# Counting the edges of a graph in windows of 12 destinations instead of 25, with a loop for what falls outside

### What is the reference?

```python
xn = _layernorm(x, axis=-1)
agg = jax.ops.segment_sum(xn[src], dst, num_segments=1250)
cnt = jax.ops.segment_sum(jnp.ones(40000), dst, num_segments=1250)
agg = agg / jnp.maximum(cnt, 1.0)[:, None]
h = xn @ w_self.T + agg @ w_neigh.T + bias
```

### What was edited?

A sub-block's tile k is compared with 12 destinations instead of 25, beginning at 0, 0, 2, 6, 10, 13, 13 and 13 for k from 0 to 7. Both comparisons become one operation, the two key operations too. The eight matmuls have 120 columns and each adds into its part of the same 250. VectorE works out which blocks have an edge outside its window; such a block goes through the loop (with the full 25) from its first round on, which replaces its sum and count. The key and value matmuls between the sub-blocks move ahead. Cut to its core:

```diff
-EXTRA = NBLK * (ROUNDS - 1)
+EXTRA = NBLK * ROUNDS
+WIN = 12
+WK = WIN * TILES
+STEP, BACK = 4, 6
+WS_OF = [min(max(STEP * k - BACK, 0), SUB - WIN) for k in range(CH)]
-KEY_AT = {3: 9}
-VAL_AT = {1: 4, 5: 5, 10: 6, 16: 7, 22: 8, 28: 9}
+KEY_AT = {1: 9}
+VAL_AT = {0: 4, 1: 5, 2: 6, 3: 7, 4: 8, 12: 9}
...
             def keys(g, k0):
-                v.tensor_tensor(srel[g % KRING], srcP[:, bass.ds(k0, CH)], kbase[:, 0:1].to_broadcast([P, CH]), ALU.add)
-                v.tensor_tensor(krel[g % KRING], keyT[:, bass.ds(k0, CH)], kbase[:, g:g + 1].to_broadcast([P, CH]),
-                                ALU.subtract).then_inc(S["key_rdy"], 1)
+                v.tensor_tensor(kr[g % KRING], KS[:, :, bass.ds(k0, CH)], wbase[:, g], ALU.subtract).then_inc(S["key_rdy"], 1)
+
+            def windows(g):
+                every = [P, CH, 128, 2]
+                return v.tensor_tensor(ohw[g % RING], iotaP.unsqueeze(1).to_broadcast(every),
+                                       kr[g % KRING].rearrange("p k (a b) -> p (k a) b", b=2).unsqueeze(2).to_broadcast(every), ALU.is_equal)
...
+            def outside():
+                w, lo, hi = (scr[0:80, o:o + 4 * NSUB].rearrange("p (b q) -> p b q", b=NSUB) for o in (2700, 2900, 3100))
+                tnum4 = scr[0:80, 1188:1192]
+                dve.wait_ge(S["vi_bc"], 1)
+                link(v.tensor_scalar(tnum4, tnum, float(STEP), -float(BACK), ALU.mult, ALU.add))
+                v.tensor_tensor(lo, tmin.unsqueeze(1).to_broadcast([80, NSUB, 4]), at, ALU.subtract)
+                v.tensor_tensor(hi, tmax.unsqueeze(1).to_broadcast([80, NSUB, 4]), at, ALU.subtract)
+                link(v.tensor_tensor(w, tnum4.unsqueeze(1).to_broadcast([80, NSUB, 4]),
+                                     ps[4][0:80, 128:128 + NSUB].unsqueeze(2).to_broadcast([80, NSUB, 4]), ALU.subtract))
+                link(v.tensor_scalar(w, w, 0.0, float(SUB - WIN), ALU.max, ALU.min))
+                v.scalar_tensor_tensor(out=lo, in0=lo, scalar=0.0, in1=w, op0=ALU.max, op1=ALU.is_lt)
+                link(v.scalar_tensor_tensor(out=hi, in0=hi, scalar=float(SUB - 1), in1=w, op0=ALU.min, op1=ALU.subtract))
+                link(v.scalar_tensor_tensor(out=hi, in0=hi, scalar=float(WIN - 1), in1=lo, op0=ALU.is_gt, op1=ALU.max))
+                link(v.tensor_tensor(hi, hi, meets, ALU.mult))
+                v.tensor_reduce(scr[0:80, 2460:2460 + NSUB], hi, AX.X, ALU.max).then_inc(S["vi_red"], 1)
...
                 dve.wait_ge(S["key_rdy"], g + 1)
-                onehots(g, g % KRING).then_inc(S["oh_rdy"], 1)
+                windows(g).then_inc(S["oh_rdy"], 1)
                 if g == 0:
+                    key_sum(7)
+                    outside()
+                if g == 1:
+                    dve.wait_ge(S["ex_row"], 1)
+                    outside_rows()
+                    key_sum(8)
+                if g == 2:
                     dve.wait_ge(S["ex_col"], 1)
-                    v.tensor_copy(scr[0:NBLK, 2632:2633], ps[4][0:NBLK, 0:1]).then_inc(S["ex_col"], 1)
-                    key_sum(7)
-                if g == 1:
+                    v.tensor_copy(scr[0:NBLK, 2632:2634], ps[4][0:NBLK, 0:2]).then_inc(S["ex_col"], 1)
+                if g == 3:
                     extras_masks()
-                if g == 2:
-                    key_sum(8)
-                if g == 3:
+                if g == 4:
                     extras_table()
...
+            def count_windows(q, h, z):
+                for k in range(CH):
+                    o = h * KEYS + WS_OF[k] * TILES
+                    ins = te.matmul(ps[q][:, o:o + WK], ohw[z][:, CH // 2 + k // 2, :, k % 2], ohw[z][:, k // 2, 0:WK, k % 2],
+                                    start=(h == 0 and k == 0), stop=(k == CH - 1), skip_group_check=True)
+                ins.then_inc(S["oh_used"], 1)
...
-                if g == 4:
+                if g == 5:
                     pe.wait_ge(S["tab_rdy"], 1)
-                count(j // 2, j % 2, g % RING, S["oh_used"])
+                count_windows(j // 2, j % 2, g % RING)
```

More of the change, by code:

```diff
@@ L180, in build @@
         cnt9 = sb("cnt9", [P, TILES, 18])
-        etabs = sb("etabs", [P, NODES])
-        keyT = etabs[:, 0:EW]
-        srcP = etabs[:, EW:EW + EW // 2].bitcast(F16)
+        etabs = sb("etabs", [P, 2 * EW + 2 * NBLK])
+        KS = etabs[:, 0:2 * EW].rearrange("p (k n) -> p k n", k=2)
+        keyT, srcP = KS[:, 0], KS[:, 1]
         cntT = etabs[0:18, :].bitcast(F16)[:, 0:NODES]
@@ L197, in build @@
         iotaP = half16[0:P, 9500:9500 + 256].rearrange("p (j b) -> p j b", b=2)
+        ohw = [b[:, 0:2 * CH * 128].rearrange("p (k j b) -> p k j b", k=CH, b=2) for b in ring]
+        kr = [half16[0:P, 9760 + 2 * CH * z:9760 + 2 * CH * (z + 1)].rearrange("p (k n) -> p k n", k=2) for z in range(KRING)]
         krel = [half16[0:P, 9760 + 2 * CH * z:9760 + 2 * CH * z + CH] for z in range(KRING)]
@@ L202, in build @@
         tab = sb("tab", [1, 2 * ITEMS + 1], I32)
-        cntacc = etabs[:, 1140:1140 + NBLK]
-        kbase = etabs[:, EW + EW // 2:EW + EW // 2 + NSUB]
+        cntacc = etabs[:, 2 * EW:2 * EW + NBLK]
+        vkeep = etabs[:, 2 * EW + NBLK:2 * EW + 2 * NBLK]
+        keep = sb("keep", [128, ROUNDS])
+        wbase = scr[0:P, 1250:1250 + 2 * CH * NSUB].rearrange("p (g k n) -> p g k n", g=NSUB, k=2)
+        items_io = big[0:NBLK, 0:2 * EXTRA].bitcast(F32)
         h_rows = nc.dram_tensor("h_rows", (NODES, ROWW), F16).ap()
@@ L212, in build @@
                  "pool_const", "pool_bd", "pool_ch", "dve_ch", "act_ch",
-                 "iota_rdy", "rng_T", "rng_S", "first_rdy", "ex_row", "ex_col", "ex_pre", "ex_sum", "tab_rdy",
+                 "iota_rdy", "rng_T", "rng_S", "first_rdy", "vi_dg", "vi_bc", "vi_red", "vi_row", "ex_row", "ex_col", "ex_pre", "ex_sum", "tab_rdy",
                  "id_rdy", "sq_req", "sq_done", "xn_rdy", "xT_mm", "xT_h", "xT_rdy",
@@ L322, in _ @@
             g.iota(scr[0:16, 1088:1089].bitcast(I32), pattern=[[1, 1]], base=0, channel_multiplier=1).then_inc(S["iota_rdy"], 1)
-            g.iota(scr[0:NBLK, 1300:1300 + EXTRA].bitcast(I32), pattern=[[1, EXTRA]], base=0, channel_multiplier=0).then_inc(S["iota_rdy"], 1)
+            g.iota(items_io.bitcast(I32), pattern=[[1, EXTRA]], base=0, channel_multiplier=0).then_inc(S["iota_rdy"], 1)
             link(g.memset(tri[:, :], 0.0))
@@ L330, in _ @@
             g.memset(ones16[:, :], 1.0).then_inc(S["pool_const"], 1)
-            g.iota(kbase[:, :].bitcast(I32), pattern=[[KEYS, NSUB]], base=0, channel_multiplier=0).then_inc(S["iota_rdy"], 1)
+            for k0, k1, step in ((0, 2, 0), (2, 5, STEP * TILES), (5, CH, 0)):
+                g.iota(wbase[:, :, 0, k0:k1].bitcast(I32), pattern=[[KEYS, NSUB], [step, k1 - k0]], base=WS_OF[k0] * TILES,
+                       channel_multiplier=0).then_inc(S["iota_rdy"], 1)
+            g.memset(wbase[:, :, 1, :], 0.0).then_inc(S["iota_rdy"], 1)
             g.memset(keyT[:, ETILES:], -4096.0).then_inc(S["pool_const"], 1)
@@ L831, in _ @@
             link(v.tensor_reduce(tmax, dn3, AX.X, ALU.max))
-            dve.wait_ge(S["iota_rdy"], 7)
+            dve.wait_ge(S["iota_rdy"], 10)
             base = scr[0:80, 1120:1120 + NSUB + 1]
@@ L836, in _ @@
             link(v.tensor_copy(tnum, scr[0:80, 1080:1084].bitcast(I32)))
-            v.tensor_copy(kbase[:, :], kbase[:, :].bitcast(I32))
+            v.tensor_copy(wbase[:, :, 0, :], wbase[:, :, 0, :].bitcast(I32))
+            v.memset(keep[:, :], 1.0)
             v.tensor_copy(bnum, scr[0:NBLK, 1088:1089].bitcast(I32))
@@ L840, in _ @@
             past = base[:, 1:NSUB + 1].unsqueeze(2).to_broadcast([80, NSUB, 4])
-            meets, under = (scr[0:80, o:o + 4 * NSUB].rearrange("p (b q) -> p b q", b=NSUB) for o in (2048, 2252))
+            meets, under = (scr[0:80, o:o + 4 * NSUB].rearrange("p (b q) -> p b q", b=NSUB) for o in (2050, 2256))
             big_t = 1024.0
@@ L850, in _ @@
             link(v.tensor_tensor(under, meets, tnum1.unsqueeze(1).to_broadcast([80, NSUB, 4]), ALU.mult))
+            v.memset(keep[:, 0:1], 0.0)
             v.tensor_reduce(scr[0:80, 2520:2520 + NSUB], under, AX.X, ALU.max).then_inc(S["rng_T"], 1)
@@ L871, in _ @@
             dve.wait_ge(S["rng_S"], 2)
-            rounds = scr[0:1, 2610:2610 + NBLK]
+            rounds, again = scr[0:1, 2610:2610 + NBLK], scr[0:1, 2620:2620 + NBLK]
             v.tensor_copy(first[0:1, :], ps[4][0:1, 0:NSUB]).then_inc(S["first_rdy"], 1)
@@ L889, in onehots, with outside_rows @@
                                        srel[k].rearrange("p (a b) -> p a b", b=2).unsqueeze(2).to_broadcast(wide), ALU.is_equal)
+            def outside():
[13 more added lines that the diff above has]
+                v.tensor_reduce(scr[0:80, 2460:2460 + NSUB], hi, AX.X, ALU.max).then_inc(S["vi_red"], 1)
+            def outside_rows():
+                dve.wait_ge(S["vi_row"], 1)
```

(48 more changed lines are left out.)

### What did one profiled run look like?

How to read it: one execution, slowest core, us unless ns; L and a number is a source line. 1 busy time by engine, 2 the same in 40 slices (tenths; PEclk the granted TensorE clock), 3 DMA queues, 4 the chain that set the end, 5 groups by cost and what they waited for, 6 DMA issues and landing times.

```text
span 761.9 us, 12139 instructions
## 1 busy us (share of the span) xinstructions
PE 725.7 (95%) x4376; PEld 448.0 (59%) x4376; DVE 410.9 (54%) x805; ACT 262.2 (34%) x386; POOL 171.5 (23%) x167
## 2 busy tenths in 40 slices
PE   6989999999799999989999999999899999999998
PEld 5645677776467655656665654445745555455554
DVE  5978977894467767686435442221244614441055
ACT  3852222121383222326625223333344533442000
POOL 3340000000007000002213227743212212221363
PEclk9999999999999999999999999999999999999999
DMA  9200003000022133001144321113166766643675
GB/s 237 99 1 1 1 1 112 1 1 14 0 71 69 57 111 111 1 1 35 47 121 134 102 55 31 34 50 111 56 224 222 256 228 236 216 136 127 197 205 167
DMA packets 24417, 73.91 MB, mean 97 GB/s; under 512 B 7058, under 2 KB 7404, under 8 KB 20273
## 3 DMA queue, kind: packets, MB, share of 16 engines
q1 hardware_dynamic: 8607, 39.74, 15.6%
q0 software_dynamic: 10768, 25.52, 11.6%
q10 hardware_dynamic: 4994, 8.01, 2.9%
HBM read 57.90 MB, written 15.31 MB: 96 GB/s over the span
## 4 chain that ended last, share of the span: by engine, by line
PE 76%; DVE 11%; ACT 6%; DMA 3%; issue 3%; DVEq 0%; POOL 0%; ACTq 0%; SPq 0%; POOLq 0%
PE banks L1295 56%; PE banks L1337 6%; PE banks L1325 6%; DMA y_rows<-xT 2%; PE banks L1638 2%; DVE st L756 1%; PE banks L1509 1%; PE banks L1318 1%; ACT W L423 1%; DMA x<-in_x 1%; PE banks L1518 1%; DVE xn L1106 1%; DVE W L733 1%; ACT big L600 1%; DVE big L981 1%
## 5 line engine op out<-in xcount | busy, mean ns | idle before, releaser
L1295 PE MATMUL banks<-W,xT 128*125 128x512 f16 (+1 forms) x1392 | 317.1, 382 | 7.7 <-ACT xT L698 2.1
L1295 PEld LDWEIGHTS banks<-W,xT 128*125 128x125 f16 (+2 forms) x1392 | 165.0, 121 | 136.2 <-issue 14.5
L1295 PE MATMUL banks<-xT,W 128*128 128x500 f16 (+1 forms) x720 | 129.5, 341 | 1.8 <-DVE xn L1245 1.4
L1295 PEld LDWEIGHTS banks<-xT,W 128*128 128x128 f16 x720 | 70.2, 98 | 59.4 <-issue 2.5
L733 DVE SCALAR_TENSOR_TENSOR W<-stg,W 128x2048 f16<-128x2048 f32 x30 | 68.5, 2304 | 42.5 <-ACT W L423 42.5
L1295 PE MATMUL banks<-W,big 128*125 128x512 f16 x360 | 81.5, 380 | 0.0
L1295 PEld LDWEIGHTS banks<-W,big 128*125 128x125 f16 x360 | 48.3, 136 | 29.2 <-issue 2.3
L1265 DVE CAST xT<-banks 128x1024 f32 x22 | 26.9, 1223 | 67.9 <-PE banks L1638 67.7
L365 POOL DMA_INDIRECT xn<-h_rows,tokidx x29 | 35.0, 1206 | 126.2 <-PE banks L1638 115.3
L354 POOL TENSOR_TENSOR big<-xn,big 125x512 f16<-125x512 f32 x20 | 23.4, 1172 | 174.8 <-ACT big L615 174.8
L423 ACT ACTIVATE W<-stg 128x2048 f16<-128x2048 f32 x30 | 56.4, 1903 | 0.0
(11 more groups left out here) (289 smaller groups left out, 853.3 us busy)
## 6 DMA issues: line engine op xcount, KB each, us to landing
stg<-in_units SPq DMA_DIRECT2D x30, 1024.0 KB, 5.0
y_rows<-xT ACTq DMA_DIRECT2D x29, 256.0 KB, 4.9
h_rows<-big POOLq DMA_DIRECT2D x10, 500.0 KB, 3.6
out_x<-x SPq DMA_DIRECT2D x10, 224.0 KB
stg<-in_wqkT SPq DMA_DIRECT2D x2, 1024.0 KB, 11.6
x<-in_x SPq DMA_DIRECT2D x2, 896.0 KB
xn<-h_rows,tokidx POOLq DMA_INDIRECT x29, 5.0
x<-in_x SPq DMA_DIRECT2D x1, 448.0 KB
```

The lines of the kernel that those rows point to most:

```text
L1295: ins = te.matmul(dst, lhs(sl, c), rhs(sr, c), start=(first and c == 0 and k == 0), stop=(last and c == n - 1 and k == 2))
```

### How fast was the old version?

| | before |
|---|---|
| time, median of 3 (lowest to highest) | 766.29 us (760.36 to 770.74) |
| profiled execution | 763.68 us, span 761.9 us, granted clock 0.996 |
| PE busy | 725.7 us (95%) |
| DVE busy | 410.9 us (54%) |
| ACT busy | 262.2 us (34%) |
| chain that ended last, by engine | PE 76%, DVE 11%, ACT 6%, DMA 3%, issue 3% |

### Did it help?

| | before | after |
|---|---|---|
| time, median (lowest to highest) | 763.86 us (760.36 to 770.74), 4 runs | 744.97 us (743.20 to 747.88), 4 runs |
| profiled execution's span | 761.9 us | 744.7 us |

A forecast was written before the change was run, and what follows sets the result against it. TensorE was taken to bound counting, VectorE level; 45 sub-blocks would save 17 to 19 us, with 4 us of added VectorE work covered and perhaps 1 us lost in the loop, giving 748 us, range 741 to 757.

The forecast's parts named there:

- TensorE bounds the stage and stays the bound, VectorE keeps 0.2 us to spare.: Counting stage: TensorE has no idle time late in it; VectorE's saving of about 1.3 us against TensorE's 1.5 leaves 0.2.
- runs level: Counting before the change: VectorE needs 1.87 us for a sub-block, TensorE 1.88 us.
- A sub-block saves 0.37 to 0.43 us, 17 to 19 us in all.: Counting on TensorE: eight matmuls cut from 250 to 120 columns, at 67 or 60 ns each instead of 113, over 45 sub-blocks.
- The price of 67 ns for a narrow matmul: Counting: taken from 384 matmuls of 128 columns in 25.8 us; eight give 0.54 us a sub-block.
- Value matmuls brought ahead cover VectorE's added operations; no gap allowed.: Counting's start: ten or so small VectorE operations, estimated at 4 us, covered by earlier groups of twelve 512-column value matmuls.
- No block is flagged, so the loop makes one pass.: Loop behind the counting: windows of twelve destinations leave two or more to spare; each extra pass would cost some 14 us.
- The 1 us set aside for it: Loop behind the counting: rebuilding five full one-hot pairs, mostly behind the last spread, loses perhaps 1 us.
- Later stages keep the gain.: Stages behind the counting: mostly TensorE's, so they keep the 17 to 19 us saved.
- the forecast of 18 us: Whole kernel: the expected gain, from 17 to 19 us saved in counting, with 748 us as the forecast time.

### Why was the prediction right in its sum, and where its steps missed?

The main cause: counting was paced by TensorE at 1.88 us for a sub-block with VectorE level at 1.87, and the change shortened both, to 1.41 and 1.22. With the columns of the matmuls put back to 250 alone (the counts are then other numbers) the kernel took 768.68 us, with the full comparison put back alone 761.85 us, with neither 744.97, and before 763.86. Putting back either one costs 17 to 24 us, the whole gain or nearly so.

- *TensorE bounds the stage and stays the bound, VectorE keeps 0.2 us to spare.* Held. TensorE was busy 50.00 of 50 us from 100 to 150 us after the change, VectorE 42.46, and a sub-block has 1.41 against 1.22 us. That VectorE "runs level" was the half of the step that mattered: with its comparisons in full it was busy 60.00 of 60 us from 100 to 160, and TensorE went at 1.86 us wherever the counts followed one another.
- *A sub-block saves 0.37 to 0.43 us, 17 to 19 us in all.* The term was mis-sized. The price of 67 ns for a narrow matmul is the busy time of transposes of 128 columns over their count. These come 16 in a row, and the work behind a row starts only at its end or later, so the 1.06 us of a row hold the last one's own 0.22 us, which nothing overlaps. Without that it is an estimated 56 ns from start to start. In an unbroken row 120 columns took 54 ns (0.43 us for eight). The saving is 1.88 - 1.41 = 0.47 us, and 45 of them 21 us. The Trainium skill, "TensorE: Matmul & The Clock Gate", section "Wait — 56ns, not 53.3ns?", gives columns divided by 2.4 GHz and some 2.5 ns more from one warm matmul's start to the next, which as an estimate is 52.5 ns for 120 columns and 106.7 ns for 250. The trace nearly agrees for 120, with 54 ns; for 250 it has 114 ns, and the measurement decides.
- *Value matmuls brought ahead cover VectorE's added operations; no gap allowed.* Half missed. The added operations cost about what was estimated, 3.3 us for ten (60.32 to 63.59 us) and 0.7 us for four more, and the two counts behind them don't wait for VectorE. The move is what covers them: with the last key matmuls alone put back to their old place the kernel took 744.07 us, with the value matmuls put back as well 756.25 us, 12.2 more. But the fifth sub-block still waited 2.29 us, behind the masks of the loop's table (78.13 to 82.03 us) and the comparison after them, and the group of twelve behind it ran at a granted clock of 0.50, that is 1.2 GHz, for part of its time: 4.49 us instead of 2.80. Before, the stage's start also had gaps, 1.9 and 0.7 us, so the gap itself took nothing off the gain; the 1.7 us of slow clock did. With twelve key matmuls moved into the gap both went, and the spread in the loop, the end of the counting on TensorE, came 3.5 us sooner. The Trainium skill, "TensorE: Matmul & The Clock Gate", section "What's actually happening", says that the clock's default is the throttled one and that activity releases it; the trace agrees, with 0.50 behind the gap and 1.00 again from 90 to 92 us, after TensorE had been busy throughout from 84.
- *No block is flagged, so the loop makes one pass.* Held. VectorE made five full pairs of one-hots behind the 45 windows (152.06 to 163.2 us), as before, and TensorE's one wait in the loop was 0.55 us in both. The 1 us set aside for it was not lost: from the loop's first count to its spread it is 5.26 us in both.
- *Later stages keep the gain.* Missed by 2.1 us in the profiled execution. Among the transposes of the means the low clock lasted over two groups of twelve instead of one: 44.08 us from the loop's spread to the attention's first product, not 41.98. Beyond, 535.57 against 535.85 us: kept. That the change itself costs the 2.1 us is not shown: with 250 columns, the full comparison, or the value matmuls at their old places this stretch took 42.43, 42.16 and 42.17 us.

So 45 x 0.47 = 21 us, less 1.7 for the slow group, is close to the 18.7 us of the counting; less 2.1 it is the 17.2 of the spans, with 0.6 from the small differences at both ends. That the forecast of 18 us was met is in part luck: a term too small and two losses that it didn't have, about 3 and 4 us, nearly cancelled. That the time came out at 744.97 us and not at 748 lies mostly in the kernel before, at 763.86 us over four runs where the forecast started from 766.29 over three.

What is open: why the clock stays low for longer among the transposes after the change. The two long waits there are the same to 0.02 us in all the profiles, 3.17 and 2.09 us. A short one of 0.22 us ahead of them is new with the change, but kernels with and without the second slow group have it: the same two groups took 4.07 and 2.70 us before, 4.38 and 3.94 after, 4.13 and 2.70 with 250 columns, 3.71 and 2.70 both with the full comparison and with the value matmuls put back, and 5.02 and 4.11 with the key matmuls moved. Each kernel has one profile, and no run here isolates it.

### What carries over to other kernels?

Where two engines hand each other work through a ring of buffers and need the same time for one piece, measure each alone (1.88 and 1.87 us here). A cut on one gives little until the other is cut as well: the shorter comparison alone nothing, the narrower matmuls alone 6.5 of the 18.5 us from the sixth count to the end of the counting, in stretches where other matmuls let VectorE get ahead. The new pace is the larger of what is left. Take the price of a narrower matmul from an unbroken row of matmuls (54 ns here), not from the busy time of short rows behind which the next work starts late (67 ns). Added bookkeeping on one engine needs independent work on the other at that very step: the same twelve matmuls, placed behind the second sub-block, left a gap of 2.3 us, and placed behind the fourth one of 0.3 us.

### What was not expected of the hardware?

A gap of 2.29 us on TensorE, in a stretch that was otherwise full, was followed by a granted clock of 0.50 in the stretch from 86 to 88 us, over 2 us after the gap had ended; from 84 to 86 us it was still 0.97. Two stages far from the edit changed their length with the granted clock, though their long waits were the same: the transposes (37.1 us before, 39.2 after, 40.3 with the key matmuls moved, from the first group of the attention's query matmuls to its first product), and the attention's projections (45.66 us after the change, at 1.00 from 213 to 217 us, and 48.97 with the value matmuls put back, at 0.50 from 222 to 226). On a difference of 19 us such terms of 2 to 3 us don't matter. Of the 3.5 us that the moved key matmuls gave in the counting, they and the spread of the runs left 0.9 us between the medians.
